# The latent projections by blocks of 512 tokens, with weights converted in the DMA queue, normalising on ScalarE, feature-major rotary keys and query weights preloaded

### Which function is being tuned?

```python
h = _layernorm(x, axis=-1)
q_latent = h @ Wqa                                  # 2048 -> 1536
q = (q_latent @ Wqb).reshape(b, s, H, Q_HEAD_DIM)   # 1536 -> 16 * 128
kv_comp = h @ Wkva                                  # 2048 -> 512 + 64
c_kv, k_pe = (kv_comp[..., :KV_LORA], kv_comp[..., KV_LORA:])
q_pe = _apply_rope(q_pe, cos, sin)
k_pe = _apply_rope(k_pe, cos, sin)
kv = (c_kv @ Wkvb).reshape(b, s, H, NOPE_DIM + V_DIM)
...
x = x + attention(...) @ Wo
x = x + (silu(h2 @ w_gate.T) * (h2 @ w_up.T)) @ w_down.T
```

### What was edited?

The first stage works on blocks of 512 tokens, of which four hold the core's own tiles and four the others; `latent_sequence` gives the order of transposes ("T") and matmul groups, and every engine's program follows it. `wqa` and `wkva` are laid out by the host so that a piece is contiguous, and are converted to bf16 by GpSimd's DMA queue, with no staging buffer and no conversion on an engine. `x` is loaded by SyncE's queue into three buffers from the start. VectorE keeps the statistics; the normalising is one ScalarE activation with scale and bias. A matmul has 512 moving columns, and groups take four PSUM banks in turn. All evictions of these groups go through ScalarE; query latents are stored by ScalarE's queue. The rotary part of the keys is worked out feature-major, straight from PSUM, with tables laid out to match. The query weights are loaded piece by piece as the last groups of query latents finish, before the last four key blocks, and `wkvb` is loaded after the stage. The rotary tables of the queries come by blocks, and the key norms are computed after five groups of the query projection. Left out below are the layout of the buffers, the semaphores, the host's layouts, and most of the removed lines, which stand in the code printed above.

```diff
+def latent_sequence(QLC, KVC):
+    def kv(blk):
+        return [("kv", blk, oc) for oc in range(KVC + 1)]
+    def mixed(groups, n, at):
+        out, t = [], 0
+        for k, g in enumerate(groups):
+            out.append(g)
+            if k in at:
+                out.append(("T", n + t, 0))
+                t += 1
+        return out
+    def latent(a, b):
+        return [("q", blk, oc) for oc in range(QLC) for blk in (a, b)]
+    early = (5, 9, 13, 17)
+    seq = [("T", n, 0) for n in range(8)] + kv(0) + kv(1)
+    seq += mixed(latent(0, 1), 8, early)
+    seq += mixed(kv(2), 12, range(4)) + kv(3)
+    seq += mixed(latent(2, 3), 16, early)
+    for blk in (4, 5, 6):
+        seq += mixed(kv(blk), 4 * blk + 4, range(4))
+    return seq + kv(7)
...
-    wqa_d = nc.dram_tensor("wqa", [D, QL], F32, kind="ExternalInput")
+    wqa_d = nc.dram_tensor("wqa", [QLC, 128, D], F32, kind="ExternalInput")
     wqb_d = nc.dram_tensor("wqb", [QL, HW], F32, kind="ExternalInput")
-    wkva_d = nc.dram_tensor("wkva", [D, KVOUT], F32, kind="ExternalInput")
+    wkva_d = nc.dram_tensor("wkva", [128, DC * KVOUT], F32, kind="ExternalInput")
...
+            for (kind, n, oc) in seq:
+                if kind == "T":
+                    e.wait_ge(sNorm, n + 1)
+                    for half in range(2):
+                        k = 2 * n + half
+                        dst = stg0v if half else stg1[:]
+                        if k >= 2:
+                            e.wait_ge(sXcp, k - 1)
+                        for j in range(8):
+                            c0 = (n % 2) * D + (half * 8 + j) * 128
+                            mm = e.transpose(dst[:, j * 128:(j + 1) * 128], xn1tm[:, c0:c0 + 128], idn_b[:])
+                        mm.then_inc(sXtr, 1)
+                    continue
+                blk = n
+                k = group_no[(kind, blk, oc)]
+                if k >= 4:
+                    e.wait_ge(frees[k - 4][0], frees[k - 4][1])
+                e.wait_ge(sXcp, 8 * (blk + 1))
+                if kind == "kv":
+                    e.wait_ge(sWa, 32)
+                    lhs, pitch, col = wkva_bf, KVOUT, oc * 128
+                    m = 64 if oc == KVC else 128
+                else:
+                    e.wait_ge(sWq[oc], 16)
+                    lhs, pitch, col = wqa_bf, 128, oc * D
+                    m = 128
+                for dcx in range(DC):
+                    mm = e.matmul(psW[0:m, (k % 4) * 512:(k % 4 + 1) * 512],
+                                  lhs[:, dcx * pitch + col: dcx * pitch + col + m],
+                                  xfm[blk % 3][:, dcx * 512:(dcx + 1) * 512], start=(dcx == 0), stop=(dcx == DC - 1))
+                mm.then_inc(sProj, 1)
             e.wait_ge(sEvA, na)
...
+            def statistics(n):
+                e.wait_ge(sXld[n % 3], 16 * (n // 3 + 1))
+                o = (n % 2) * 24
+                if n >= 2:
+                    e.wait_ge(sAgg, n - 1)
                 for j in range(D // 512):
+                    op = e.bn_stats(bnb2[:, o + j * 6:o + (j + 1) * 6], xring[n % 3][:, j * 512:(j + 1) * 512])
                 op.then_inc(sStat, 1)
+                e.wait_ge(sStat, n + 1)
+                e.bn_aggr(st1[:, 4 * n:4 * n + 2], bnb2[:, o:o + 24]).then_inc(sAgg, 1)
+            def shift(n):
+                e.wait_ge(sRstd, n + 1)
+                e.tensor_scalar(out=st1[:, 4 * n + 3:4 * n + 4], in0=st1[:, 4 * n:4 * n + 1],
+                                scalar1=st1[:, 4 * n + 2:4 * n + 3], scalar2=-1.0, op0=ALU.mult,
+                                op1=ALU.mult).then_inc(sNb, 1)
+            for n in range(3):
+                statistics(n)
+                shift(n)
+            for (kind, n, oc) in seq:
+                if kind == "T":
+                    blk, t = n // 4, n % 4
+                    if t == 0 and blk >= 3:
+                        e.wait_ge(sProj, last_group[blk - 3] + 1)
+                    for half in range(2):
+                        src = stg0v if half else stg1[:]
+                        e.wait_ge(sXtr, 2 * n + half + 1)
+                        e.tensor_copy(out=bass.AP(xfm[blk % 3], half * 8 * 512 + t * 128,
+                                                  [[DC * 512, 128], [512, 8], [1, 128]]),
+                                      in_=bass.AP(src.tensor, src.offset, [list(src.ap[0]), [128, 8], [1, 128]])
+                                      ).then_inc(sXcp, 1)
+                    if n + 3 < NT:
+                        statistics(n + 3)
+                        shift(n + 3)
+                elif kind == "kv" and oc == KVC:
+                    blk = n
+                    k = group_no[(kind, blk, oc)]
+                    ps = psW[:, (k % 4) * 512:(k % 4 + 1) * 512]
+                    tb = slice((blk % 2) * 512, (blk % 2 + 1) * 512)
+                    e.wait_ge(sProj, k + 1)
+                    e.wait_ge(sKtab[blk % 2], 16 * (blk // 2 + 1))
+                    if blk:
+                        e.wait_ge(sKpe, blk)
+                    e.tensor_tensor(out=krope[0:64, 0:512], in0=ps[0:64], in1=ktab[0:64, tb], op=ALU.mult)
+                    e.tensor_tensor(out=krope[0:32, 512:1024], in0=ps[32:64], in1=ktab[64:96, tb], op=ALU.mult)
+                    e.tensor_tensor(out=krope[32:64, 512:1024], in0=ps[0:32], in1=ktab[96:128, tb],
+                                    op=ALU.mult).then_inc(sKrot, 1)
+                    e.wait_ge(sKrot, blk + 1)
+                    e.tensor_tensor(out=key_columns(kodd[0], 0, 64, 0, blk), in0=by_tiles(krope[0:64, 0:512]),
+                                    in1=by_tiles(krope[0:64, 512:1024]), op=ALU.add).then_inc(sKpe, 1)
...
+            def normal(n):
+                e.wait_ge(sNb, n + 1)
+                if n >= 2:
+                    e.wait_ge(sXtr, 2 * (n - 1))
+                e.activation(out=xn1tm[:, (n % 2) * D:(n % 2 + 1) * D], in_=xring[n % 3][:], func=AF.Identity,
+                             scale=st1[:, 4 * n + 2:4 * n + 3], bias=st1[:, 4 * n + 3:4 * n + 4]).then_inc(sNorm, 1)
+            for n in range(3):
+                inverse_std(n)
+                if n < 2:
+                    normal(n)
+            ev, qn = 0, 0
+            for (kind, n, oc) in seq:
+                if kind == "T":
+                    if n + 2 < NT:
+                        normal(n + 2)
+                    if n + 3 < NT:
+                        inverse_std(n + 3)
+                    continue
+                if kind == "kv" and oc == KVC:
+                    continue
+                blk = n
+                k = group_no[(kind, blk, oc)]
+                ps = psW[:, (k % 4) * 512:(k % 4 + 1) * 512]
+                e.wait_ge(sProj, k + 1)
+                ev += 1
+                if kind == "kv":
+                    e.activation(out=key_columns(c_kv, 0, 128, oc * S, blk), in_=by_tiles(ps),
+                                 func=AF.Copy).then_inc(sEvA, 1)
+                    continue
+                slot = qn % 4
+                if qn >= 4:
+                    e.wait_ge(sQlS[slot], 16 * (qn // 4))
+                e.activation(out=qlst[:, slot * 512:(slot + 1) * 512], in_=ps, func=AF.Copy).then_inc(sEvA, 1)
+                e.wait_ge(sEvA, ev)
+                e.dma_start(out=qlat_sc.ap()[oc][:, blk * 512:(blk + 1) * 512],
+                            in_=qlst[:, slot * 512:(slot + 1) * 512]).then_inc(sQlS[slot], 16)
+                qn += 1
...
         def gpsimd_program(e):
+            hk = DC * KVOUT // 2
+            for k in range(2):
+                e.dma_start(out=wkva_bf[:, k * hk:(k + 1) * hk], in_=wkva_d.ap()[:, k * hk:(k + 1) * hk]).then_inc(sWa, 16)
+            for oc in range(QLC):
+                e.dma_start(out=wqa_bf[:, oc * D:(oc + 1) * D], in_=wqa_d.ap()[oc]).then_inc(sWq[oc], 16)
             for lcx in range(QLC):
+                e.wait_ge(sProj, group_no[("q", 3, lcx)] + 1)
                 e.dma_start(out=wqb_bf[:, lcx * HW:(lcx + 1) * HW],
                             in_=wqb_d.ap()[lcx * 128:(lcx + 1) * 128, :]).then_inc(sWqb, 16)
+            e.wait_ge(sProj, len(groups))
+            e.wait_ge(sKpe, NB)
+            e.wait_ge(sXcp, 2 * NT)
+            for cx in range(KVC):
+                e.dma_start(out=wkvb_bf[:, cx * VW:(cx + 1) * VW],
+                            in_=wkvb_d.ap()[cx * 128:(cx + 1) * 128, :]).then_inc(sWkvb, 16)
...
         def sync_program(e):
             e.dma_start(out=idn_f[:], in_=idnf_d.ap()).then_inc(sConstD, 16)
             e.dma_start(out=idn_b[:], in_=idnb_d.ap()).then_inc(sConstD, 16)
+            for n in range(NT):
+                if n % 4 == 3:
+                    blk = n // 4
+                    if blk >= 2:
+                        e.wait_ge(sKpe, blk - 1)
+                    e.dma_start(out=ktab[:, (blk % 2) * 512:(blk % 2 + 1) * 512],
+                                in_=ktab_d.ap()[blk]).then_inc(sKtab[blk % 2], 16)
+                if n >= 3:
+                    e.wait_ge(sNorm, n - 2)
```

(105 more changed lines are left out.)

167 lines of the change are left out of this document (41 added, 126 removed).

### What does the profiler show before the change?

One profiled execution on the slowest core, in us unless ns is written; L12 is line 12 of the kernel. 1 busy time (PEld: TensorE's weight loads), 2 busy tenths in 40 slices (PEclk: granted clock), 3 DMA queues, 4 the chain that ended last, 5 costly groups with the idle time before them and its releaser, 6 DMA issues.

```text
span 5924.1 us, 75654 instructions; the slowest of 8 cores (5883.9 to 5924.1 us)
## 1 busy us (share of the span) xinstructions
PE 4636.3 (78%) x24992; PEld 2232.3 (38%) x24992; DVE 2444.9 (41%) x3809; ACT 946.5 (16%) x1368; POOL 1742.6 (29%) x1577
## 2 busy tenths in 40 slices
PE   1666658777777772849999999995639999999998
PEld 1565643333333321323343343343214334334333
DVE  0333334788788874133323323325232332332333
ACT  0000001265666660000000000000000000000000
POOL 3000011266666671142232232220042223323220
PEclk9777779888888885979999999998769999999997
DMA  6111123100000005044353453433324435435431
GB/s 196 54 59 57 54 72 97 35 16 15 16 15 16 15 10 190 11 156 129 127 171 124 133 171 119 138 100 149 107 93 149 145 112 170 147 110 171 142 114 71
DMA packets 255720, 588.60 MB, mean 99 GB/s; under 512 B 43120, under 2 KB 65904, under 8 KB 242032
## 3 DMA queue, kind: packets, MB, share of 16 engines
q1 hardware_dynamic: 246704, 527.14, 27.8%
q0 software_dynamic: 8640, 56.63, 3.1%
HBM read 550.14 MB, written 39.85 MB: 100 GB/s over the span
## 4 chain that ended last, share of the span: by engine, by line
PE 61%; DVE 18%; issue 7%; DMA 5%; ACT 4%; POOL 3%; DVEq 1%; SPq 0%; ACTq 0%; POOLq 0%
PE psW L624 15%; PE psW L630 15%; PE bank L643 10%; PE psW L410 7%; DVE x L927 5%; PE psW L582 4%; DVE acc_d L823 3%; PE psW L458 3%; ACT pring L1001 3%; DVE bnb L674 1%; DMA wstC<-wo 1%; PE bank L532 1%; DVE pring L792 1%; DMA xringC<-x 1%; POOL xn L1136 1%
## 5 line engine op out<-in xcount | busy, mean ns | idle before, releaser
L643 PE MATMUL bank<-gated,wd_bf 128*128 128x512 bf16 x4096 | 977.1, 381 | 110.1 <-DVE gated L915 39.2
L624 PE MATMUL psW<-xn,wg_bf 128*128 128x512 bf16 x4096 | 937.0, 382 | 86.0 <-DVE xn L904 86.0
L630 PE MATMUL psW<-xn,wu_bf 128*128 128x512 bf16 x4096 | 933.1, 381 | 0.0
L927 DVE TENSOR_TENSOR x<-bank,x 128x512 f32<-128x512 f32 x1024 | 707.1, 692 | 380.2 <-PE bank L643 317.1
L915 DVE TENSOR_TENSOR gated<-silu,psW 128x512 bf16<-128x512 f32 x256 | 176.2, 688 | 1612.7 <-PE psW L630 1612.7
L1150 POOL CAST wd_bf<-wtmp 128x1024 bf16<-128x1024 f32 x256 | 261.2, 1040 | 1645.8 <-PE bank L643 1507.3
L1104 POOL TENSOR_TENSOR acc_p<-acc_p,pring 128x512 f32<-128x512 f32 (+3 forms) x464 | 566.3, 1221 | 307.5 <-DVE pring L792 271.2
L1001 ACT ACTIVATE pring<-psW,bnd 128x1024 bf16<-128x1024 f32 (+3 forms) x640 | 604.7, 982 | 133.4 <-PE psW L515 89.5
L624 PEld LDWEIGHTS psW<-xn,wg_bf 128*128 128x128 bf16 x4096 | 403.2, 98 | 580.5 <-issue 117.1
L643 PEld LDWEIGHTS bank<-gated,wd_bf 128*128 128x128 bf16 x4096 | 332.6, 96 | 754.6 <-issue 514.8
L630 PEld LDWEIGHTS psW<-xn,wu_bf 128*128 128x128 bf16 x4096 | 402.5, 98 | 488.7 <-issue 23.2
(11 more groups left out here) (145 smaller groups left out, 3628.5 us busy)
## 6 DMA issues: line engine op xcount, KB each, us to landing
wtmp<-wgT SPq DMA_DIRECT2D x256, 512.0 KB, 5.5
wtmp<-wuT SPq DMA_DIRECT2D x256, 512.0 KB, 5.5
wtmp<-wdT SPq DMA_DIRECT2D x256, 512.0 KB, 5.7
xring<-x POOLq DMA_DIRECT2D x32, 1024.0 KB, 5.2
wstC<-wo SPq DMA_DIRECT2D x32, 1024.0 KB, 6.3
xringC<-x POOLq DMA_DIRECT2D x16, 1024.0 KB, 5.8
y<-wtmp SPq DMA_DIRECT2D x16, 1024.0 KB, 3.9
wst<-wqa SPq DMA_DIRECT2D x16, 768.0 KB, 4.7
```

Source lines behind the costliest of these rows:

```text
L624: mm = e.matmul(psW[:, (s % 2) * 512:(s % 2 + 1) * 512], wg_bf[:, c0:c0 + 128], xn2[:, dcx * TH + s * 512: dcx * TH + (s + 1) * 512], star ...
L630: mm = e.matmul(psW[:, (2 + s % 2) * 512:(3 + s % 2) * 512], wu_bf[:, c0:c0 + 128], xn2[:, dcx * TH + s * 512: dcx * TH + (s + 1) * 512], ...
L643: mm = e.matmul(pb[:, 0:512], wd_bf[:, hc * D + dcx * 128: hc * D + (dcx + 1) * 128], gated[:, hc * TH + s * 512: hc * TH + (s + 1) * 512] ...
L927: e.tensor_tensor(out=x2[:, sl], in0=pb[:, 0:512], in1=x2[:, sl], op=ALU.add).then_inc(sAcc, 1)
```

### How fast was the old version?

| before | value |
|---|---|
| times of 3 runs | 5907.81, 6435.37, 6512.63 us |
| profiled execution: time | 5926.13 us |
| profiled execution: span of the slowest core (core 1) | 5924.1 us |
| spans of the 8 cores | 5883.9 to 5924.1 us |
| granted TensorE clock, core 1 | 0.899 |
| PE busy | 4636.3 us (78% of the span) |
| DVE busy | 2444.9 us (41%) |
| POOL busy | 1742.6 us (29%) |
| ACT busy | 946.5 us (16%) |
| DMA, mean over the span | 99 GB/s |

### Faster or slower?

The kernel now needs 8.0% less time.

The ratio of the times, after over before, is 0.9201 with a 95% interval of 0.9172 to 0.9231: the kernel is 8.0% faster. The profiled execution took 5,420.68 us, where that of before took 5,926.13 us. The spans of the eight cores after are 5,402.8 to 5,419.1 us.

The account below looks back on a forecast made before the run. TensorE's order of work was taken to bound the first stage. Query projection start 67 + 315 + 57 + 20 = 459 us, 452 us earlier; 5,924 - 452 + 10 = 5,482, rounded to 5,485 us, range 5,425 to 5,580 us.

Parts of the forecast that it names:

- The place: First stage: the query projection starts at 459 us instead of 911, 452 us earlier; later stages are untouched.
- three waits of TensorE: First stage: first x tile until 120.9 us, normalised tiles (busy 159.45 of 250 us), query weights until 910.7 us.
- 10 had been added: Behind the first stage: key norms moved into the query projection and wkvb loaded later, 10 us for both.
- The start: First stage: eight tiles of x (8.4 MB) land at half of some 250 GB/s, so TensorE starts near 67 us.
- The matmuls: First stage: 1,408 matmuls of 512 columns replace 5,632, at 0.224 us each at clock 0.92, 315 us.
- The transposes: First stage: the 24 remaining tiles cost three quarters of 38.3 + 37.4, 57 us.
- The allowance of 15 us for stalls and 5 for the handover: First stage up to the query projection: 20 us added to the start, matmuls and transposes.
- The base: Whole kernel before: 5,924 us, from which the sum subtracts 452 us and adds 10 us.
- The clock: First stage: granted clock 0.77 between 250 and 500 us before; new matmuls priced at the query projection's 0.92.
- The danger named: Later stages: denser first stage costs a tenth of clock, about 440 us, giving 5,925 us; chance of within 2% 0.03.

### Why was the prediction right, and where its terms were off?

The main cause of the measured gain is that TensorE is kept fed through the first stage, and holds its clock because of it. Before, the stage from 130 to 860 us was busy 474 of 730 us at a granted clock of 0.79; after, it is busy 329 of 344 us at 0.99, and the query projection starts at 430.3 instead of 910.8 us. That this is waiting, and the clock that goes with it, and not the width of the matmuls was shown from both sides. With nothing changed in the kernel before but the order, the next tile normalised ahead of this tile's evictions, it took 5,722 us: 184 of some 484 us. With the change complete but its matmuls cut back to 128 columns, each with its own weight load, it took 5,438 us: all but 17 us of the gain stayed.

The parts, the first three put one after the other into the kernel before, the last three each taken out of the changed kernel:

| part | what it was worth |
|---|---|
| order: statistics and normalising a tile ahead | 184 us (5,906 to 5,722), 50 us of it matmul time, at a clock of 0.91 instead of 0.79 |
| x loaded early, beside the weights | 46 us (5,722 to 5,676) |
| no round trips for the rotary keys | at most 73 us (5,676 to 5,603) |
| query weights during the stage | 44 to 47 us (undone: 5,468) |
| 512 columns instead of 128 | 17 us (undone: 5,438) |
| normalising on ScalarE instead of VectorE | nothing that shows (undone: the query projection starts at 428 us) |

From the third of these kernels (5,603 us) to the changed kernel with narrow matmuls (5,438 us) are 165 us, of which the query weights are 46. The two traces say where the other 119 lie. The stage starts at 108 us, behind the last conversion of `wqa` on GpSimd, and at 87 us with the conversion in the DMA queue: 21 us. TensorE stands still for 88 of 453 us in the one, 45 us of it for a PSUM bank and 42 us for the copies of the transposed tile, and for 16 of 360 us in the other, which has four banks and blocks of 512 tokens: 72 us. Its matmul time in the stage is 365 and 344 us: 21 us. That the banks, the blocks and the conversions are the causes is argued from these waits; none of them was run alone.

Point by point:

- The place was right: the prediction put the gain on the start of the query projection and on nothing behind it. It named three waits of TensorE, for the first tile of x, for normalised tiles and for the query weights, and a run for each of them moved the time. It did not name the round trips of the rotary keys, worth up to 73 us, which its new sum left out without pricing them. It expected that start 452 us earlier, and it came 480 us earlier; the work behind it grew by 9 us, where 10 had been added. 5,485 us were predicted and 5,421 us measured in the profiled execution; the ratio, put on the profiled 5,926 us of before, gives 5,453 us, and on the other runs of before, near 5,905 us, 5,433 us. The profiled 5,421 us lies 4 us below the stated range of 5,425 to 5,580 us, the 5,453 and 5,433 us inside it.
- The start was mis-sized. The first group was expected at 67 us, when eight tiles of x would have landed at half of the DMA rate; it came at 85.5 us. The eighth tile had landed by 72.7 us, so the share of the rate was too kind by some 6 us: all DMA queues together were busy for 96% of the first 60 us, and the first eleven tiles of x took 12 to 30 us each to land, 16 us in the median, where a tile took 5.2 us in the old stage. The other 13 us are the order of work, which the sum did not have: the first group stands behind the transposes of the eighth tile, these waited for the copies of the seventh, and VectorE made those only after the statistics of the ninth tile, which landed at 78.7 us. The four tiles that the first group reads had been copied by 61.1 us.
- The matmuls were right: 315 us expected for 1,408 wide ones at clock 0.92, 313 us measured in a stage at 0.99.
- The transposes were mis-sized: 57 us were expected for 24 tiles, from their busy time in the old stage. In the timeline of after, the sixteen of a tile hold up the matmuls from 311.85 to 312.74 us, 0.89 us, which is 21 us for 24 tiles. The old figure was paid at clock 0.79, and busy times of neighbours overlap.
- The allowance of 15 us for stalls and 5 for the handover was a little large: TensorE waited 10.4 us for copies between 86 and 430 us, and 2.7 us at the handover. With 313 and 21 us that is, to 2 us, the 345 us of the stage, 47 us less than forecast, more than the 18 us lost at the start.
- Part of the closeness is luck: the start was 18 us late and the stage 47 us short, and the two partly cancel; the 9 us behind them were met.
- The base was mis-sized. The sum started from the profiled 5,924 us, which was some 20 us above the other runs of that kernel.
- The clock was the step that the sum did not have. It named the 0.77 of the old stage beside its waits and priced the new matmuls from the query projection at 0.92, close to what came, but counted no gain from the clock and took the transposes at the old one. The clock followed the waits: its mean in the stage was 0.79 with the old order, 0.91 with the next tile ahead, 0.99 without the key round trips, 0.98 with narrow but unbroken matmuls, and in the old order it fell to 0.50 while TensorE waited 5 us for a tile. The Trainium skill says in "TensorE: Matmul & The Clock Gate" under "What's actually happening" that the default state is throttled and activity releases it; these four stages agree with it.
- The danger named, that a denser stage would cost clock in all later stages and bring the time back to 5,925 us, did not come: the granted clock of the slowest core rose from 0.899 to 0.931 over the span. From attention to the end, stretch by stretch, it was 0.85, 0.78, 1.00, 0.93 and 0.97 after, and 0.84, 0.78, 1.00, 0.93 and 0.95 before.

### What carries over to other kernels?

When TensorE waits once a tile for a chain of small steps on other engines, look first at the order inside those engines' programs: an engine that evicts this tile before it prepares the next one makes TensorE wait for both, and moving two blocks of code recovered 184 us here. A wait of TensorE can be paid twice, as idle time and as a lower granted clock on the matmuls behind it (here 135 and 50 us), so count a removed wait above its own length. Before widening matmuls or moving work to another engine, ask whether TensorE would see it: here the width was worth 17 us and the engine that normalises nothing that showed.

### What did the runs show of the hardware?

- Matmuls of 128 columns with a weight load each ran at 57.7 ns each when unbroken, at a clock of 0.98, four of them 231 ns against 219 ns for one of 512 columns: the weight load, 98 ns in its own record, was almost wholly hidden behind the matmuls.
- With the next tile ahead, gaps of 0.45 to 1.5 us, four or five around the 5 to 7 us of a tile's key and value matmuls, were enough to bring the granted clock down to 0.50 (1.2 GHz, where 1.00 is 2.4) behind some tiles, and its mean in the stage to 0.90; without the two gaps of the key round trip the mean was 0.99, though waits of up to 1.8 us for a bank remained.
- With the weights of the stage (2048 x 2112 float32, 17.3 MB) and x in flight together from the first microsecond, the DMA engines were 96% busy, and a megabyte of x, which landed in 5.2 us (median) in the stage before, took 12 to 30 us, 16 us in the median.
